# Second layer, step 0: six row tiles instead of four kept for step 1's search, and visits and additions at other places

## The edit

LATE grows from tiles 7 to 10 to tiles 5 to 10. The turned probabilities of tiles 5 and 6 stay in the two ST buffers, the other four where they were. The slots of ScalarE's visits and the rounds of the additions are new lists; tile 5 is scaled and copied at slots 93 and 95. PE's adjacency product of step 1 uses banks 6 and 7 the other way round, and the first one runs before the last late tile has been turned.

```diff
--- before.py
+++ after.py
@@ -115,9 +115,9 @@
     ps = nc.alloc_psum_tensor("ps", [P, 8 * 512], F32)
 
     OWN_SCRATCH = [ps[:, 1536:1536 + N], scratch0]
-    LATE = range(7, NT)
+    LATE = range(5, NT)
     QK_NODES = view(oU, NP).rearrange("p (k m) -> p k m", m=P)
-    LATE_PT = [view(oF[0] + i * NP, NP) for i in range(len(LATE))]
+    LATE_PT = [ST[1], ST[0]] + [view(oF[0] + i * NP, NP) for i in range(4)]
     ACT_SCRATCH = [view(oHT + 704 * i, N // 2).bitcast(BF16) for i in range(2)]
 
     bound, signs, base = deg, rsum, rad
@@ -248,21 +248,23 @@
         e.drain().then_inc(stage[i], 1)
         e.wait_ge(stage[i], 5)
 
-    TURNED = ([58, 60, 86, 88, 91, 94], [73, 76, 87, 90, 92, 95])
-    SCALED = [61, 64, 89, 92, 95]
-    XA_TURNED = [62, 87, 90, 93]
-    SCORES = [64, 89, 92, 95]
+    TURNED = ([61, 64, 86, 89, 92], [75, 78, 87, 90, 93, 95])
+    SCALED = [65, 69, 90, 93]
+    XA_TURNED = [66, 88, 91, 94]
+    SCORES = [68, 90, 93, 95]
+    P_SCALED = [93]
+    P_TURNED = [95]
     Y_KEPT = 27
-    LATE_SCALED = [3, 6, 10, 14]
-    LATE_TURNED = [5, 9, 13, 15]
+    LATE_SCALED = [1, 4, 7, 10, 13, 16]
+    LATE_TURNED = [4, 7, 10, 13, 16, 20]
     G0_KEPT = [4, 6, 7, 9, 11, 12, 14, 16, 17, 19, 21]
     G1_KEPT = [5, 7, 8, 10, 12, 13, 15, 17, 18, 20, 21]
-    XU_KEPT = [21, 26, 31, 36, 41, 46, 51, 56, 60, 65, 70]
-    G2_KEPT = [22, 27, 32, 37, 42, 47, 52, 56, 61, 66, 71]
+    XU_KEPT = [21, 26, 31, 36, 41, 46, 51, 56, 61, 67, 72]
+    G2_KEPT = [22, 27, 32, 37, 42, 47, 52, 57, 63, 68, 73]
     TURN_LATER = (1,)
-    WA_KEPT = 82
+    WA_KEPT = 84
     LATE_TURNS = range(0, 4)
-    P_ADDED = ([8, 9, 10, 11, 11, 12, 13, 14, 15, 16, 16], [5, 6, 8, 9, 11, 12, 14, 15, 16, 17, 18])
+    P_ADDED = ([8, 9, 10, 11, 11, 12, 13, 14, 15, 16, 16], [6, 8, 9, 11, 12, 14, 15, 16, 17, 18, 20])
     PAIR = 2
     TRIALS = ROUNDS * PAIR
     MOVES = TRIALS - PAIR
@@ -324,7 +326,7 @@
             e.wait_ge(S["x_beta"], NT)
             e.dma_start(spill.rearrange("(t p) d -> p t d", p=P), F[0]).then_inc(S["x_spilled"], 16)
             load_at_blocks("p3_product", 2)
-            e.wait_ge(S["att_done"], LATE[0])
+            e.wait_ge(S["att_done"], LATE[2])
             at_block(0, 0)
             at_block(1, 1)
             e.wait_ge(S["qk2_done"], NT)
@@ -611,9 +613,11 @@
                 e.activation(PT[t % 2][:, 0:N], PT[t % 2][:, 0:N], ACT.Identity, scale=rk[:, t:t + 1]).then_inc(S["p_scaled"], 1)
 
             def turned_late(t):
-                if t == LATE[0]:
+                if t == LATE[2]:
                     e.wait_ge(S["x_spilled"], 16)
                 e.wait_ge(S["pt_turned"], t + 1)
+                if t < LATE[2]:
+                    e.wait_ge(S["att_done"], t - 1)
                 e.activation(LATE_PT[t - LATE[0]], ps[:, 0:NP], ACT.Copy).then_inc(S["pt_copied"], 1)
 
             def kept_late(t):
@@ -676,6 +680,10 @@
                     xa_turned(XA_TURNED.index(slot))
                 if slot in SCORES:
                     scores(SCORES.index(slot))
+                if slot in P_SCALED:
+                    scale_p(LATE[0] + P_SCALED.index(slot))
+                if slot in P_TURNED:
+                    turned_late(LATE[0] + P_TURNED.index(slot))
 
             def visit_second(slot):
                 if slot in LATE_SCALED:
@@ -697,16 +705,14 @@
             tiles(softmax(0))(e)
             lead(0, 0, visit_first)
             lead(0, 1, visit_first)
+            scaled(4)
+            scale_p(6)
             xa_turned(4)
+            turned_late(6)
             scores(4)
-            turned(0, 6)
-            scaled(5)
-            xa_turned(5)
             scale_p(7)
+            scores(5)
             turned_late(7)
-            scores(5)
-            scaled(6)
-            xa_turned(6)
             scale_p(8)
             scores(6)
             scores(7)
@@ -1100,7 +1106,7 @@
             def add_p4(t):
                 e.wait_ge(S["p4_product"], t + 1)
                 e.wait_ge(S["xu_kept"], t + 1)
-                e.scalar_tensor_tensor(out=F[0][:, t, :], in0=bank(6 + t % 2), scalar=rinv[:, t:t + 1], in1=F[0][:, t, :],
+                e.scalar_tensor_tensor(out=F[0][:, t, :], in0=bank(7 - t % 2), scalar=rinv[:, t:t + 1], in1=F[0][:, t, :],
                                        op0=ALU.mult, op1=ALU.add).then_inc(S["p4_added"], 1)
 
             def add_attention(t):
@@ -1353,14 +1359,15 @@
                     last = e.matmul(acc, lhs[:, k, :], rhs[:, k, :], start=(k == 0), stop=(k == NT - 1 and not last_open))
                 return last
 
-            def adjacency_product(name, rhs, base_bank, loads_before, free, with_self):
+            def adjacency_product(name, rhs, base_bank, loads_before, free, with_self, swapped=False):
 
                 def body(t, b, p):
                     e.wait_ge(S[f"at{b}_in"], 16 * (loads_before[b] + p + 1))
                     two_back(e, S[free], t)
-                    last = product(bank(base_bank + b), STk[b], rhs, with_self)
+                    acc = bank(base_bank + (1 - b if swapped else b))
+                    last = product(acc, STk[b], rhs, with_self)
                     if with_self:
-                        last = e.matmul(bank(base_bank + b), ident, rhs[:, t, :], start=False, stop=True)
+                        last = e.matmul(acc, ident, rhs[:, t, :], start=False, stop=True)
                     last.then_inc(S[f"{name}_product"], 1)
                 return body
 
@@ -1609,8 +1616,10 @@
             for t in range(LATE[0]):
                 attention(0, t)
             turn_xa(LATE[0] - 1)
+            turn_pt(LATE[1], LATE[1] % 2)
             project_qk(LATE[0] - 1)
-            for t in LATE:
+            late_scores(LATE[0])
+            for t in LATE[1:]:
                 late_scores(t)
                 if t < NT - 1:
                     turn_pt(t + 1, (t + 1) % 2)
@@ -1618,20 +1627,21 @@
             e.wait_ge(S["qk2_kept"], NT)
             e.wait_ge(S["pt_copied"], NT)
             tiles(logits(1))(e)
-            late_attention(7)
-            late_attention(8)
-            turn_xa(7)
-            late_attention(9)
-            turn_xa(8)
-            late_attention(10)
-            turn_xa(9)
-            turn_xa(10)
-            e.wait_ge(S["xa_copied"], NT)
+            late_attention(LATE[0])
+            for t in LATE[1:]:
+                late_attention(t)
+                turn_xa(t - 1)
+            e.wait_ge(S["xa_copied"], NT - 1)
             e.wait_ge(S["u_in"], 64)
             e.wait_ge(S["exp_done"], 2 * NT)
             for t in range(NT):
                 b = t % 2
-                adjacency_product("p4", F[2], 6, (12, 10), "p4_added", True)(t, b, t // 2)
+                if t == 1:
+                    e.wait_ge(S["xa_copied"], NT)
+                adjacency_product("p4", F[2], 6, (12, 10), "p4_added", True, True)(t, b, t // 2)
+                if t == 0:
+                    turn_xa(NT - 1)
+                    e.wait_ge(S["xa_copied"], LATE[0])
                 if t >= 2:
                     e.wait_ge(S["xu_kept"], t - 1)
                 e.matmul(bank(b), ident, F[1][:, t, :], start=True, stop=False)
```

## The computation

```python
def _adj_from_feats(Xa, W1, W2, W3):
    Q = Xa @ W1
    K = Xa @ W3
    logits = Q @ W2 @ K.T / TAU
    ...
    probs = jax.nn.softmax(vals, axis=1)
    csum = jnp.cumsum(probs, axis=1)
    k_i = jnp.sum(csum < P_TOP, axis=1) + 1
    ...
    return jax.nn.softmax(masked, axis=1)
S = S + jnp.eye(n, dtype=X.dtype)
R = S / jnp.clip(S.sum(axis=1, keepdims=True), 1e-12)
Xf, Xa = (X, X)
for s in range(STEPS):                      # two steps
    A = _adj_from_feats(Xa, W1, W2, W3)
    Xf = R @ Xf
    Xa = A @ Xa
    Z = Z + (Xf @ U1s[s] + Xa @ U2s[s])
```

## Where the time went without the edit

| | |
|---|---|
| time, median of 3 | 1791.34 us |
| time of the profiled execution | 1789.83 us |
| its span | 1788.0 us |
| busy: PE, VectorE (DVE), ScalarE (ACT), GpSimd (POOL) | 78%, 81%, 61%, 37% |
| 600 to 700 us (step 0: search): PE, DVE, ACT busy | 28.4, 98.8, 87.7 us |
| 700 to 795 us (step 0: picks): PE, DVE, ACT busy | 76.3, 76.2, 60.5 us |
| 795 to 842 us (last scores, logits of step 1) | 35.8, 17.7, 22.6 us |
| 901 to 1105 us (step 1: search, adjacency products) | 201.1, 185.9, 198.1 us |
| 1105 to 1171 us (step 1: end of the search, first pick) | 27.4, 65.2, 52.6 us |

### Profiler output for the unedited kernel

How to read it: one execution, slowest core, us unless ns; L and a number is a source line. 1 busy time by engine, 2 the same in 40 slices (tenths; PEclk the granted TensorE clock), 3 DMA queues, 4 the chain that set the end, 5 groups by cost and what they waited for, 6 DMA issues and landing times.

```text
span 1788.0 us, 13538 instructions
## 1 busy us (share of the span) xinstructions
PE 1388.4 (78%) x3942; PEld 668.3 (37%) x3956; DVE 1444.6 (81%) x2093; ACT 1091.7 (61%) x1721; POOL 661.4 (37%) x491
## 2 busy tenths in 40 slices
PE   7999989869999511988789998478983009888796
PEld 3444445434444200553334443234551004443342
DVE  6645666369999999765969999999969979889843
ACT  3202225379999699735999999867353016575631
POOL 0000002135666365301546656520000019898830
PEclk9999999999999765999889998779987559999999
DMA  7602322100021000001011113004032110211201
GB/s 296 224 0 97 117 92 65 66 0 1 17 66 63 1 0 0 1 33 47 1 33 33 49 33 126 24 1 146 33 120 105 47 65 31 78 48 38 76 1 62
DMA packets 30144, 104.38 MB, mean 58 GB/s; under 512 B 4945, under 2 KB 5841, under 8 KB 29945
## 3 DMA queue, kind: packets, MB, share of 16 engines
q1 hardware_dynamic: 30072, 103.56, 16.6%
HBM read 97.69 MB, written 5.86 MB: 58 GB/s over the span
## 4 chain that ended last, share of the span: by engine, by line
DVE 44%; PE 30%; issue 10%; POOL 8%; ACT 5%; DMA 2%; SPq 0%; ACTq 0%; DVEq 0%; POOLq 0%
DVE ps L1063 11%; DVE arena L1063 10%; POOL arena L459 7%; DVE arena L1253 7%; PE ps L1353 6%; PE ps L1379 4%; PE ps L1585 4%; PE ps L1426 4%; DVE ps L1175 2%; PE ps L1487 2%; PE ps L1396 2%; PE ps L1677 1%; PE ps L1448 1%; DVE arena L1168 1%; DVE arena L1177 1%
## 5 line engine op out<-in xcount | busy, mean ns | idle before, releaser
L1353 PE MATMUL ps<-arena 128*128 128x512 f32 x814 | 360.4, 599 | 13.8 <-ACT arena L641 10.4
L450 POOL TENSOR_SCALAR arena<-arena 128x1 f32<-128x1 f32 x192 | 190.5, 992 | 294.4 <-ACT arena L565 292.6
L565 ACT ACTIVATE arena<-arena 128x1354 bf16<-128x1354 f32 x192 | 273.5, 1425 | 8.4 <-POOL arena L444 2.4
L1063 DVE SCALAR_TENSOR_TENSOR ps<-arena 128x1354 f32<-128x1354 f32 x168 | 274.0, 1631 | 0.5
L1063 DVE SCALAR_TENSOR_TENSOR arena<-arena 128x1354 bf16<-128x1354 f32 x168 | 272.8, 1624 | 0.5
L573 ACT ACTIVATE arena<-arena 128x1354 bf16<-128x1354 f32 x192 | 270.8, 1410 | 0.0
L1677 PE MATMUL ps<-arena 128*128 128x512 f32 x528 | 217.0, 570 | 45.5 <-ACT arena L831 27.6
L1353 PEld LDWEIGHTS ps<-arena 128*128 128x128 f32 x814 | 155.8, 192 | 207.8 <-issue 191.9
L451 POOL TENSOR_SCALAR arena<-arena 128x1 f32<-128x1 f32 x192 | 225.1, 1173 | 18.6
L459 POOL TENSOR_TENSOR arena<-arena 128x1354 f32<-128x1354 f32 x72 | 221.6, 3107 | 27.5 <-DVE arena L1319 27.5
L1585 PE MATMUL ps<-arena 128*128 128x512 f32 x396 | 189.8, 630 | 21.3 <-ACT arena L630 18.2
(11 more groups left out here) (193 smaller groups left out, 1906.4 us busy)
## 6 DMA issues: line engine op xcount, KB each, us to landing
arena<-adjT_blocks SPq DMA_DIRECT2D x44, 704.0 KB, 4.2
arena<-score_rows SPq DMA_DIRECT2D x24, 677.0 KB, 4.4
arena<-adj_rows SPq DMA_DIRECT2D x22, 704.0 KB, 4.5
arena<-adjT_rows SPq DMA_DIRECT2D x22, 704.0 KB, 5.5
arena<-L_gnn_U SPq DMA_DIRECT2D x4, 1024.0 KB, 8.1
x_spill<-arena SPq DMA_DIRECT2D x1, 2816.0 KB, 9.1
arena<-x_spill SPq DMA_DIRECT2D x1, 2816.0 KB, 12.1
out<-arena SPq DMA_DIRECT2D x2, 1280.0 KB
```

The source lines that it names most:

```text
L450: step(e.tensor_scalar(ge[:, c], signs[:, c], float(N), mid[:, c], ALU.add, ALU.mult))
L565: e.activation(ACT_SCRATCH[0], E[:, t, :], ACT.Sign, bias=mid[:, t:t + 1], accum_out=signs[:, t:t + 1]).then_inc(S["act_sum"], 1)
L1063: e.scalar_tensor_tensor(out=OWN_SCRATCH[passes[0] % 2], in0=E[:, t, :], scalar=mid[:, t:t + 1], in1=E[:, t, :], op0=ALU.is_gt, op1=ALU.mu ...
L1353: last = e.matmul(acc, lhs[:, k, :], rhs[:, k, :], start=(k == 0), stop=(k == NT - 1 and not last_open))
```

## On the chip

New time over old: 0.9832, so faster.

The kernel after takes 1758.99 us (median of 4 runs, 1758.44 to 1760.01) against 1789.34 us before in the same rounds: a ratio of 0.9832, 95% interval 0.9816 to 0.9847, some 30 us. The profiled executions have spans of 1756.7 and 1788.0 us, a difference of 31.3 us. In the new file the same lines stand a little lower: L1174 is the first pass of a pick (before L1168), L1109 the addition (L1103), L1509 the turn (L1502), L1592 the attention product (L1585), L634 and L661 the copies (L630, L657), L1188 the last instruction of a pick.

The account below looks back on a forecast made before the run. VectorE, searching thresholds and picking row tiles, was taken to set the pace, held up by waits in steps 0 and 1. Sum: 1791.3 - 16 + 3 - 16 + 2 = 1764 us, range 1757 to 1776.

Parts of the forecast that it names:

- Step 1's additions: Step 1: adding tile 0 after round 6 and tile 1 after round 8 removes most of VectorE's 16.2 us wait for ScalarE's copies.
- The wait that was left: Step 1: about 1 us of VectorE's wait stays at tile 0 and some at the tight tiles, 2 us in all.
- four more visits of ScalarE: Step 1: four more ScalarE visits run under the search, beside two more late attention products of about 10 us each.
- the forecast's 4: Step 1: adjacency products start some 4 us later.
- ScalarE's wait in step 0: Step 0: 13.4 us waiting for transposes of tiles 0 and 1 delays tile 2's copy to 709.20 us; later slots bring it near 700.
- The loop of 13.25 us a tile: Step 0: PE's loop outlasts a 10 us pick; with only tiles 2, 3, 4 in it, the last pick ends about 16 us earlier.
- Hiding the moved work: Step 1: two attentions end some 10 us later, which PE's 34.70 us of idle time before tile 2 can hold.
- The 3 us taken back for a low clock of PE: Step 0's end: PE idles more, so its first scores and logits may run at the lower clock; 3 us added.

## Review

### Why the prediction was right, and where its terms were off

The forecast was 1764 us (1757 to 1776), faster; measured are 1758.99 us. The main cause of the outcome is the re-timing: VectorE and ScalarE, each working in a fixed order, stood at calls that had been placed before their inputs were ready. With all visits and additions moved and the late tiles left at four, the kernel took 1764.58 us, 0.9853 of before; with the two more late tiles but the visits of step 0's tiles 0 and 1 and the additions left where they were, 1784.69 us, 0.9972 of before. So about 26 of the 30 us come from the new slots and rounds.

In the bullets, "step 1" is the stretch from the start of its search to the turn of its tile 2, and the time to the last pick counts from step 0's turn of tile 0.

- **Step 1's additions: right.** The forecast said that VectorE's 16.2 us of waiting for ScalarE's copies would go if the first two additions came after rounds 6 and 8. Moved alone, in the kernel before, they took 16.0 us out of step 1 (329.92 to 313.92 us) and the whole kernel to 1775.89 us. Put back alone, in the kernel after, they cost 17.0 us there, as a wait of 15.11 and one of 5.48 us, and the kernel took 1775.80 us.
- **The wait that was left: mis-sized.** The forecast left 2 us in step 1; 3.62 us remained, all at the first addition. With the additions moved and four late tiles this wait is zero, so it is the price of six. The copy that the addition waits for sits at slot 21 as before, but it starts 83.3 us after the search and no longer 79.0. The forecast named four more visits of ScalarE; they take about 0.5 us each, 2 us of the 4.4. The rest is a wait that it had not named: at slot 7 ScalarE waits 2.45 us for a late attention product. Rows of the kernel after, the product, the next one and the copy (line 627):

```profile
843.69 12.34 PE L1359 MATMUL ps<-arena 128*128 128x512 f32 x22 [4.06 <-ACT arena L645]
...
857.20 9.71 PE L1359 MATMUL ps<-arena 128*128 128x512 f32 x22 [0.74 <-ACT arena L645]
```

```profile
856.06 0.60 ACT L627 ACTIVATE arena<-ps 128x512 f32<-128x512 f32 x1 [2.45 <-PE ps L1359]
```

  The product took 12.34 us at a granted clock of 0.78, after 4.06 us without work; the same product took 9.71 us at 1.00. An estimate from these rows: at the higher clock it would have ended at 853.4 us, before ScalarE came for it at 853.6, so this wait is where the low clock cost something. No run tests that. The first adjacency product started 66.4 us after the search instead of 59.0, 7.4 us later and not the forecast's 4; ScalarE did not wait for it at slot 21.

- **ScalarE's wait in step 0: right.** ScalarE waited 13.4 us at the copies of tiles 0 and 1, long before anybody needed its results, and so reached tile 2 at 709.20 us, 9 us after it had been turned. With the visits three to five slots later the wait is 4.2 us and tile 2 is copied at 698.10 us. Alone this took 9.8 us off the time to the last pick (187.49 to 177.68 us) and brought the kernel to 1781.11 us, 0.9958 of before; with six late tiles it took 9.1 us off (180.43 to 171.37 us).
- **The loop of 13.25 us a tile: right.** VectorE picks a tile in 10 us and was held at that of PE's attention loop. Two tiles fewer in the loop took 7.4 us off alone (187.49 to 180.09 us) and 6.9 us beside the new visits (178.31 to 171.37 us). Both together took off 16.1 us, 1.1 us less than their sum of 17.2. The forecast had 16 us and no wait of VectorE left; its 16.9 us of waits became 0.6 us.
- **Hiding the moved work: right, at a price.** The two products that left step 0 run under step 1's search. The forecast let two attentions end 10 us later, to be held by PE's 34.70 us of idle time before the turn of tile 2; they and a small product behind them ended 8.8 us later, and 13.30 us stayed idle. That this time shrank by 21.4 us is mostly not the late products: with only the additions moved it was 13.70 us already, and with six late tiles and the old additions it was 30.23 us. VectorE's earlier pick of tile 2 accounts for 12.65 us of it. The price of the late tiles is the 3.4 us between 313.92 and 317.27 us in step 1. Against 7 us gained in step 0 the late tiles are worth 4 to 6 us net (1764.58 against 1758.99 us, ratios 0.9853 and 0.9832).
- **The 3 us taken back for a low clock of PE: wrong.** The forecast added 3 us because the first scores and logits of PE might run at the lower clock. Part of them did: this stretch table of the kernel after (stretch, span, busy time and count of PE, PEld, DVE, ACT and POOL, granted clock, DMA) shows 0.69 in the last 22 us before the logits and 1.00 in them.

```profile
764.00:786.00 22.00, 14.07 (x74) 12.79 (x72) 12.21 (x14) 6.62 (x9) 0.00 (x0) 0.69 0.00 0
786.00:820.00 34.00, 26.21 (x66) 11.80 (x67) 15.69 (x10) 17.60 (x30) 0.00 (x0) 1.00 0.00 0
```

  But it cost nothing against before: from the last pick's end to the logits it is 9.6 us in the kernel after (776.34 to 785.97 us) and 9.5 us in the kernel before (794.46 to 803.97 us), which had run its last scores at a granted clock of 0.64, 4.12 us for what took 2.72 us at 1.00. The step that failed is to charge for a slow clock without asking whether the work that runs slowly, the scores of tile 9 in 5.06 us, is on the path, and whether the old kernel had not paid the same. No run here holds the clock up, so that these scores are off the path is read from the equal times, not tested.
- **What no term held.** 2.0 us of the 31.3 arose before anything that the change touches, in the first logits (last section). Step by step the spans differ by 2.0 + 16.0 + 12.65 + 0.65 = 31.3 us; the forecast had 0 + 13 + 14 + 0 = 27. The 4.3 us by which the spans shrank more than forecast are thus 3 us of clock that was not paid, 2.0 us of chance and 0.65 us behind step 1, less 1.35 us in step 1. So the forecast's closeness owes nothing to the 2 us of luck: they moved the result away from it.

### What to carry to other kernels

Where an engine works through a fixed list in which other engines' calls are interleaved, a wait at one call delays every later one. Read its waits in a stretch as well as those of the engine on the critical path: a wait of 11.8 us at a copy that nobody needed yet cost 9 us some 90 us later. Moving work off a path that is bound by waits pays less than it seems when the cheap move, to call later, has not been made: here the moved work brought 4 to 6 us, the later calls 26 us. And a later call can make the next one late: the additions moved alone gave 16 us back in their own step, but the part behind it became 4 us longer in the profiled execution, behind a wait of ScalarE of 4.95 us at a call that had not been moved. And look at the clock where a product is waited for, not over a stage: by the estimate above, a product that took 12.34 us instead of 9.71 made ScalarE wait here.

### What the runs showed of the hardware

The first logits of step 0, whose code is the same in all eight kernels, took one of two times in the profiled executions. Timeline rows of the kernel before and then of the kernel after:

```profile
343.87 6.85 PE L1487 MATMUL ps<-arena 128*128 128x512 f32 x12 [0.80 <-ACT arena L545]
```

```profile
344.04 4.78 PE L1494 MATMUL ps<-arena 128*128 128x512 f32 x12 [0.80 <-ACT arena L547]
```

The granted clock in them, from the stretch tables of the kernel before and then the kernel after:

```profile
343.80:351.20 7.40, 6.85 (x12) 3.02 (x12) 2.01 (x2) 2.52 (x3) 0.00 (x0) 0.71 0.79 295
```

```profile
343.90:350.10 6.20, 4.78 (x12) 2.20 (x12) 2.81 (x2) 3.26 (x5) 0.00 (x0) 1.00 0.88 327
```

1.00 is the 2.4 GHz level; 0.71 is a mix of it with the 1.2 GHz level. What stood before was nearly the same in both: 20.3 and 20.6 us of PE work in 24 us, at 0.95 and 0.93. The kernel after with the visits of step 0's tiles 0 and 1 put back drew the slow one as well (6.86 us), and both reach the turn of tile 0 some 2 us later than the other six (606.97 and 607.16 us against 604.33 to 604.97 us). The kernel with four late tiles and all the re-timing drew 6.65 us in step 1's first logits instead of 4.78 us. Near the end of the program one group of 37 records took 17.48 us at 0.82 in the kernel with the visits put back and 15.90 us at 0.91 in the kernel after, again in the same code. The Trainium skill, "TensorE: Matmul & The Clock Gate", Part 1, says that the point at which the clock rises varies from run to run of one kernel. These rows agree, with 1.6 to 2.1 us each time. A difference of 2 us between two single profiles is therefore no evidence here; the parts of the step that a change touches are.
